# Router logits with the weights as the stationary operand, a third transpose bank, weight folding and variances on GpSimd, and steps in another order

## The chip, the cores and the metric

The kernel runs on one core of a Trainium2 chip. The metric is the device time of one execution in microseconds, from the first to the last instruction of the core and the little that lies around them. Matrix products run on TensorE (PE in the rows; PEld is its weight load), elementwise work on VectorE (DVE), ScalarE (ACT) and GpSimd (POOL), and SyncE (SP) issues most DMAs. Each engine works through its own instructions in order; between engines only semaphores order the work.

## The reference

Four images of 2048 tokens with 256 channels. Each row is normalised; the result xn goes through a linear attention block without softmax and through a mixture of 16 experts with a fixed capacity of 512 tokens; both are added to xn.

```python
xn = _layernorm(x)
# attention: h = layernorm(xn)*w + b; q, k, v = h @ qkv_w.T + qkv_b
attn = einsum('btc,bsc->bts', q, k) / sqrt(C)
o = einsum('bts,bsc->btc', attn, v) @ proj_w.T + proj_b          # plus its residual xn
# experts: all 8192 rows of xn
score = softmax(xf @ Wg + bg); gate = max(score); idx = argmax(score)
pos = running count of earlier tokens with the same idx           # kept if pos < 512
h = relu(buf @ W1 + b1); y = h @ W2 + b2                          # per expert, 512 slots
out = where(keep, y[idx, pos] * gate, 0)
x = xn + (xn + o) + out
```

## The kernel before

**Front part.** Rows lie 128 to a tile, 16 tiles (8 pairs) to an image. Since the attention has no softmax, an image needs only its Gram matrix G of the doubly normalised rows z, and one 256x256 matrix M = A G B, with A and B folded once from the attention weights. For each pair `transposes(b, k)` turns z into a PSUM bank, ACT rounds it to `zT_hi` (`save_hi`) and DVE keeps the rest as `zT_lo` (`low_zT`); `gram` adds the pair to G; `logits` multiplies it by the router weights; later `out_pair` multiplies it by M and DVE adds the result to x (`sum_pair`). I call the loop in which image b is transposed stage b: stage 0 (image 0: transposes, gram, logits), stage 1 (image 1 the same, while `chain_mirror`, `chain_t`, `chain_m` make M of image 0), stage 2 (output of image 0 beside image 2), stage 3 (output of image 1 beside image 3), then the Gram matrix of image 3 and the outputs of images 2 and 3.

**What sets the order.** The order is written out by hand, one list of steps per engine. A step that waits holds up all that stands behind it on its engine. The loads come in SP's order.

**Statistics.** `stats` (DVE, `bn_stats`, L1032) and `variances` (eleven short DVE operations, L1040 to L1052) work on groups of tiles (`GROUPS`); `roots` takes the square root on ACT, `scales` makes the factors on DVE, then `normalise` makes z, three pairs on DVE (L1070), the others on ACT (L800).

**Folding.** `fold_dots` and `fold_scale` (DVE, L1093 and L1097) take twelve products of a 128x256 weight tile with the norm's bias or weight together with their sums; `fold_shift` makes a shift, GpSimd subtracts it from the tiles (L428), and TensorE multiplies them (`fold`, L604 and L608).

**Routing.** The logits of a tile are 32 columns, 16 of the rounded weights and 16 of their rest: four matmuls with the tile's zT as stationary operand (L574, L575). DVE finds maximum, choice, count and place (`route_logits` to `route_records`), TensorE the counts of the rows above (`prefix`), and GpSimd scatters one record per token to a table in HBM (L441, 64 scatters of 128). Images 0 to 2 are one unit each, image 3 is two. SP reads the table back (L364) when all scatters have landed; GpSimd gathers the rows of expert 0 and 1 by it (L469), DVE normalises them (L1208), TensorE turns them (`xn_transposes`, L732).

**Experts.** 16 experts, two in each pass of a loop: hidden layer (L747 to L749, 48 matmuls of 512 columns), transposes for the next expert, output layer (L765 to L767), then a scatter of the sums to the output.

SP issues the last loads and stores of the front part in this order; the first wait holds back all that follows:

```python
sp.wait_ge(meta_scattered, NB * J * 16)
sp.dma_start(rec[:]..., table...).then_inc(rec_loaded, 16)
store(2, halves[1])
store(3, halves[0])
store(3, halves[1])
sp.wait_ge(w_lo_ready, PIECES)
load_weights(1)
```

## Time and profile before

| | us |
|---|---|
| median of 3 runs | 586.98 (585.20 to 587.26) |
| profiled execution, its own time | 587.75 |
| its span, first to last instruction | 586.0 |
| PE busy | 546.1 (93%) |
| PEld busy | 506.5 (86%) |
| DVE busy | 382.5 (65%) |
| ACT busy | 333.5 (57%) |
| POOL busy | 351.2 (60%) |
| mean granted TensorE clock | 0.958 of full |

Times in rows count from the start of the span. A row of the timeline is one instruction, or some alike; in brackets stands how long the engine had stood idle before it and what released it. Matmuls overlap, so the time that one costs is the distance between starts, not its duration. PEclk is TensorE's granted clock, 1.00 for 2.4 GHz and 0.50 for 1.2 GHz. The page's shares are means over the whole span; the front part (up to about 203 us) and the expert loop behind it have different limits, and are read apart.

### The profile page before, as it was taken

Reading aid. Unit: us, or ns where it says so; the run is one execution under the profiler, and the core shown is the slowest. Engines: PE = TensorE matmul, PEld = TensorE weight load, DVE = VectorE, ACT = ScalarE, POOL = GpSimd, SP = SyncE. Lnnn points to the kernel's source line nnn. Section 1 sums busy time; section 2 is a strip of 40 time slices with the busy share of each in tenths; the row PEclk is TensorE's granted clock in tenths of the full one; section 3 lists DMA queues with packets and bytes.
Section 4 is the critical chain, followed back from the end, with each engine's and each line's share of the span. In section 5 each row is a group of like instructions: output and inputs, shape, how many; then the busy total and the mean of one; then the engine's idle time right before and its main releaser. Section 6 shows DMA issues by size and latency. Waiting matters only on the chain.

```text
span 586.0 us, 10908 instructions
## 1 busy us (share of the span) xinstructions
PE 546.1 (93%) x3609; PEld 506.5 (86%) x3609; DVE 382.5 (65%) x867; ACT 333.5 (57%) x543; POOL 351.2 (60%) x402
## 2 busy tenths in 40 slices
PE   7698999999994599999999999999999999999992
PEld 6597989999994589989989899899899898998992
DVE  5875768686653466856857757668567576685740
ACT  1355556585464085674754945847649458476450
POOL 3022074724785568778677778677677686776212
PEclk9697979999998699999999999999999999999997
DMA  7800301062124366265363561651644625626101
GB/s 259 295 0 1 145 2 74 3 216 82 67 74 156 124 218 209 65 224 182 113 223 126 168 211 43 222 188 59 213 139 125 219 75 195 209 64 216 38 28 36
DMA packets 42076, 77.76 MB, mean 133 GB/s; under 512 B 9982, under 2 KB 29966, under 8 KB 40259
## 3 DMA queue, kind: packets, MB, share of 16 engines
q1 hardware_dynamic: 30786, 54.10, 26.8%
q0 software_dynamic: 11264, 23.34, 12.5%
q8 instruction: 14, 0.23, 0.2%
q14 instruction: 12, 0.09, 0.1%
HBM read 62.35 MB, written 17.04 MB: 135 GB/s over the span
## 4 chain that ended last, share of the span: by engine, by line
PE 77%; DVE 7%; issue 5%; POOL 4%; DMA 3%; ACT 1%; POOLq 0%; SPq 0%; DVEq 0%; ACTq 0%
PE bank L765 10%; PE bank L766 10%; PE bank L767 10%; PE bank L747 10%; PE bank L748 10%; PE bank L749 10%; POOL slot_records L441 4%; PE bank L556 3%; PE bank L732 2%; PE bank L546 2%; PE bank L575 2%; PE bank L557 2%; DVE st L1032 1%; PE bank L574 1%; DMA xs<-in_L_attn_x 1%
## 5 line engine op out<-in xcount | busy, mean ns | idle before, releaser
L869 ACT ACTIVATE relu<-bank,b1T 128x512 f32<-128x512 f32 x128 | 88.4, 691 | 134.6 <-PE bank L749 114.6
L765 PE MATMUL bank<-w_hi,hT_hi 128*128 128x256 f32 x512 | 146.2, 286 | 0.3 <-DVE hT_lo L1214 0.3
L766 PE MATMUL bank<-w_lo,hT_hi 128*128 128x256 f32 x512 | 144.9, 283 | 0.0
L767 PE MATMUL bank<-w_hi,hT_lo 128*128 128x256 f32 x512 | 144.8, 283 | 0.0
L1214 DVE TENSOR_TENSOR hT_lo<-relu,hT_hi 128x512 fp32r<-128x512 f32 x128 | 88.3, 692 | 85.2 <-ACT hT_hi L870 83.9
L441 POOL DMA_INDIRECT slot_records<-meta,dst x64 | 64.3, 1004 | 67.4 <-DVE meta L1182 48.9
L747 PE MATMUL bank<-xnT_hi,w_hi 128*128 128x512 f32 x256 | 100.0, 391 | 1.5 <-DVE xs L1200 1.5
L748 PE MATMUL bank<-xnT_lo,w_hi 128*128 128x512 f32 x256 | 99.8, 390 | 0.0
L749 PE MATMUL bank<-xnT_hi,w_lo 128*128 128x512 f32 x256 | 99.7, 389 | 0.0
L765 PEld LDWEIGHTS bank<-w_hi,hT_hi 128*128 128x128 f32 x512 | 98.2, 192 | 0.6 <-DVE hT_lo L1214 0.5
L766 PEld LDWEIGHTS bank<-w_lo,hT_hi 128*128 128x128 f32 x512 | 98.3, 192 | 0.0
L767 PEld LDWEIGHTS bank<-w_hi,hT_lo 128*128 128x128 f32 x512 | 98.2, 192 | 0.0
L469 POOL DMA_INDIRECT xg<-in_L_attn_x,idx_x x64 | 85.0, 1328 | 18.1 <-issue 15.6
L483 POOL DMA_INDIRECT out<-res,idx_o x64 | 66.8, 1043 | 43.8 <-issue 20.8
L870 ACT ACTIVATE hT_hi<-bank,b1T 128x512 fp32r<-128x512 f32 x128 | 87.6, 684 | 0.0
L477 POOL DMA_INDIRECT res<-out,idx_o x64 | 68.5, 1070 | 20.0 <-issue 19.4
L1214 DVE TENSOR_TENSOR w_lo<-w,w_hi 128x1024 fp32r<-128x1024 f32 x64 | 74.2, 1218 | 0.5
L856 ACT ACTIVATE w_hi<-w 128x1024 fp32r<-128x1024 f32 x64 | 62.8, 1076 | 0.0
L457 POOL TENSOR_TENSOR gate<-ones 128x2 f32<-128x2 f32 x74 | 42.1, 568 | 31.4 <-DMA out<-res,idx_o 22.6
L747 PEld LDWEIGHTS bank<-xnT_hi,w_hi 128*128 128x128 f32 x256 | 48.1, 188 | 11.5 <-DVE xnT_lo L1214 1.7
L749 PEld LDWEIGHTS bank<-xnT_hi,w_lo 128*128 128x128 f32 x256 | 48.1, 188 | 10.1
L748 PEld LDWEIGHTS bank<-xnT_lo,w_hi 128*128 128x128 f32 x256 | 48.1, 188 | 9.3
(151 smaller groups left out, 943.9 us busy)
## 6 DMA issues: line engine op xcount, KB each, us to landing
w<-in_L_ffn_W SPq DMA_DIRECT2D x32, 1024.0 KB, 7.6
out<-xs SPq DMA_DIRECT2D x8, 1024.0 KB, 4.1
xs<-in_L_attn_x SPq DMA_DIRECT2D x6, 1024.0 KB, 8.7
xs<-in_L_attn_x SPq DMA_DIRECT2D x4, 512.0 KB, 7.5
b2b<-in_L_ffn_b SPq DMA_DIRECT2D x16, 128.0 KB, 5.6
slot_records<-meta,dst POOLq DMA_INDIRECT x64, 2.2
xg<-in_L_attn_x,idx_x POOLq DMA_INDIRECT x64, 6.2
res<-out,idx_o POOLq DMA_INDIRECT x64
```

Of the source, the lines that this page charges most:

```text
L441: nc.gpsimd.indirect_dma_start(out=table, out_offset=bass.IndirectOffsetOnAxis(ap=dst[b][:, j:j + 1], axis=0), in_=meta[b][:, j, :], in_of ...
L469: nc.gpsimd.indirect_dma_start(out=xg[q][:, s, :], out_offset=None, in_=xrows, in_offset=bass.IndirectOffsetOnAxis(ap=idx_x[q][:, s:s + 1] ...
L477: nc.gpsimd.indirect_dma_start(out=res[q][:, s, :], out_offset=None, in_=orows, in_offset=bass.IndirectOffsetOnAxis(ap=idx_o[q][:, s:s + 1 ...
L747: mm(h_ps[n % 4][:], w1_hi[q][:, c, cols], xnT_hi[:, c, :], start=(c == 0), stop=False)
L748: mm(h_ps[n % 4][:], w1_hi[q][:, c, cols], xnT_lo[:, c, :], start=False, stop=False)
L749: last = mm(h_ps[n % 4][:], w1_lo[q][:, c, cols], xnT_hi[:, c, :], start=False, stop=(c == KC - 1))
L765: mm(y, hT_hi[:, n, rows], w2_hi[q][:, n, :], start=(n == 0), stop=False)
L766: mm(y, hT_hi[:, n, rows], w2_lo[q][:, n, :], start=False, stop=False)
L767: last = mm(y, hT_lo[:, n, rows], w2_hi[q][:, n, :], start=False, stop=(n == HC - 1))
L869: nc.scalar.activation(relu[n % 2][:], h_ps[n % 4][:], ACT.Relu, bias=bias)
L870: nc.scalar.activation(hT_hi[:, n, :], h_ps[n % 4][:], ACT.Relu, bias=bias).then_inc(h_hi_ready, 1)
L1214: return v.tensor_tensor(lo, value, hi.bitcast(F32), ALU.subtract)
```

## The change

*Logits.* `wg2` grows to 128 columns (96 of them zero) and becomes the stationary operand. For four tiles at a time, four matmuls of 512 columns give the logits turned (`lt_ps`, 32 rows used); ACT copies them to SBUF (`save_lt`), and four transposes turn them back (`turn_logits`) into one bank for a whole image. `prefix` now writes the bank of the turned logits.

*Transposes.* For images 0 and 1 three PSUM banks take turns, then two as before. Folding uses the chain's bank.

*Statistics.* Groups are new: two, six and eight tiles for image 0, halves for image 1, whole images for 2 and 3. The variances of four groups go to GpSimd, in 14 operations. All z comes from ACT.

*Folding.* GpSimd makes the twelve products, DVE sums them with two reductions.

*Order.* Steps of PE, ACT and DVE are written in another order; the memsets of the gather buffers leave the scatter loop; the first expert's transposes stand behind all output pairs; ACT doesn't wait for the stores of images 2 and 3 ahead of the experts, and SP not for the cleared table. Some SBUF tiles share memory or lie elsewhere (`Mf` is `G`; so `save_gram` of the next image waits for `low_m`).

The diff, cut to its core:

```diff
-GROUPS = ((0, 0, 4), (0, 4, 8), (0, 8, J), (1, 0, JH), (1, JH, J), (2, 0, JH), (2, JH, J), (3, 0, JH), (3, JH, J))
+GROUPS = ((0, 0, 2), (0, 2, 8), (0, 8, J), (1, 0, JH), (1, JH, J), (2, 0, J), (3, 0, J))
+VAR_ON_POOL = (1, 2, 3, 4)
+VAR_ON_DVE = (0, 5, 6)
-    LOADS = [[slice(0, 4), slice(4, 8), slice(8, 12), slice(12, 16)]] + ...
+    LOADS = [[slice(0, 2), slice(2, 8), slice(8, 16)]] + ...
+        Mf = G
...
+        def tr_bank(b, k):
+            n = pairs_before(b, k)
+            if b < 2:
+                return (tr_ps + o_ps[0:1])[n % 3], n - 2
+            return tr_ps[(n + 1) % 2], n - 2 if n == 2 * PAIRS else n - 1
...  gpsimd
+            def variances(n):
+                pool.wait_ge(stats_ready, n + 1)
...
+                link(g.tensor_scalar(t[:, 4, js], var2[b][:, 0, js], EPS, None, ALU.mult))
+                g.tensor_tensor(var2[b][:, 1, js], t[:, 4, js], t[:, 5, js], ALU.add).then_inc(var_ready[n], 1)
...
+            def fold_products(os):
+                for o in os:
+                    nc.gpsimd.tensor_tensor(wbias[:, o, :], wqkv[:, o, :], nb_[:], ALU.mult).then_inc(fold_step, 1)
+                    pool.wait_ge(fold_step, 2 * o + 1)
+                    nc.gpsimd.tensor_tensor(wqkv[:, o, :], wqkv[:, o, :], nw[:], ALU.mult).then_inc(fold_step, 1)
+            variances(1)
+            variances(2)
+            pool.wait_ge(fold_w_loaded, 64)
+            fold_products(range(0, 3))
+            variances(3)
+            fold_products(range(3, 6))
+            for k in range(2):
+                add_xn(0, k)
             pool.wait_ge(shift_ready, 1)
...
+            variances(4)
+            for k in range(2, PAIRS // 2):
+                add_xn(0, k)
...
-                if u == len(UNITS) - 1:
-                    pool.wait_ge(g_done, NB)
-                    for q in range(2):
-                        nc.gpsimd.memset(xg[q][:], 0.0).then_inc(idx_copied, 1)
...  after the scatters
+            pool.wait_ge(g_done, NB)
+            for q in range(2):
+                nc.gpsimd.memset(xg[q][:], 0.0).then_inc(idx_copied, 1)
+            pool.wait_ge(o_done, (NB - 1) * PAIRS)
+            nc.gpsimd.memset(res[0][:], 0.0).then_inc(idx_copied, 1)
             pool.wait_ge(rec_loaded, 16)
...  tensor
+            def logits(b, n, prefixes=0):
+                if prefixes > 0:
+                    pe.wait_ge(prefix_read, prefixes)
...
+                    pe.wait_ge(lt_saved, PAIRS // 2 * b + n)
+                pe.wait_ge(zT_lo_ready, pairs_before(b, 2 * n + 2))
+                columns = slice(4 * n * P, (4 * n + 4) * P)
+                for c in range(KC):
+                    mm(lt_ps[:], wg2[:, c, :], zT_hi[b % 2][:, c, columns], start=(c == 0), stop=False)
+                    last = mm(lt_ps[:], wg2[:, c, :], zT_lo[b % 2][:, c, columns], start=False, stop=(c == KC - 1))
+                last.then_inc(lt_done, 1)
+            def turn_logits(b, n):
...
+                for j in range(4 * n, 4 * n + 4):
+                    last = nc.tensor.transpose(lg_ps[:, j * 2 * E:(j + 1) * 2 * E],
+                                               lgT[n % 2][:, (j - 4 * n) * P:(j - 4 * n + 1) * P], ident[0:2 * E, 0:2 * E])
...  stage 1, k = 2 to 4
-                if k == 2:
-                    fold()
+                if k == 2:
+                    turn_rows()
+                if k == 3:
+                    fold()
+                    prefix(0, 5)
+                if k == 4:
+                    chain_mirror(0)
...  stage 2
                 if k == 0:
-                    logits(1, PAIRS - 1)
+                    transposes(2, 0)
+                    logits(1, 3)
+                    gram(2, 0)
+                    out_pair(0, 0)
...
                 out_pair(3, k)
-                if k == PAIRS - 3:
-                    xn_transposes(0, 0)
+            xn_transposes(0, 0)
...  scalar
+            def save_lt(b, n):
+                act.wait_ge(lt_done, PAIRS // 2 * b + n + 1)
+                nc.scalar.activation(lgT[n % 2][:], lt_ps[0:2 * E, :], ACT.Copy).then_inc(lt_saved, 1)
...  stage 3, its first steps
+            roots(6)
+            normalise(3, 0)
+            normalise(3, 1)
+            save_gram(2)
+            save_hi(3, 0)
+            save_lt(2, 3)
...
-            for b in range(2, NB):
-                act.wait_ge(o_stored[b], 32)
...  vector
             def fold_shift():
+                dve.wait_ge(fold_step, 12)
+                link(v.tensor_reduce(sums[:], wqkv[:], AX, ALU.add))
...
+            def fold_bias():
+                link(v.tensor_reduce(dots[:], wbias[:], AX, ALU.add))
...  stage 0, from pair 3
+            low_zT(0, 3)
             stats(1, 4, JH)
             low_zT(0, 4)
+            stats(1, JH, 10)
             low_zT(0, 5)
             fold_shift()
             low_zT(0, 6)
+            scales(3)
+            fold_bias()
             low_zT(0, 7)
+            stats(1, 10, J)
...  end of stage 1
             low_zT(1, 7)
             low_m(0)
+            variances(5)
+            scales(5)
             low_zT(2, 0)
...  before the experts
+            for k in range(4, 6):
+                sum_pair(3, k)
+            low_weights(0, 0, range(PIECES // 2, PIECES))
+            sum_pair(3, 6)
+            sum_pair(3, 7)
             normalise_rows(0, 0, 0)
```

## Rows read from the trace of the kernel before

**Rows 1.** Busy time by stretch: us, busy per engine, PEclk, DMA share, GB/s.
```profile
79.10:86.10 7.00, 7.00 (x32) 6.64 (x33) 4.45 (x22) 2.69 (x8) 5.47 (x6) 0.56 0.03 2
...
214.50:576.00 361.50, 360.73 (x2372) 331.16 (x2370) 242.54 (x412) 225.74 (x334) 254.68 (x277) 1.00 0.44 146
```

**Rows 2.** Chain that ended last: start us, us, what, 180 to 203 us.
```profile
180.22 2.79 DMA slot_records<-meta,dst
...
183.03 2.91 DMA rec<-slot_records
...
191.13 2.75 DMA xg<-in_L_attn_x,idx_x
...
202.68 0.49 PE bank L747
```

**Rows 3.** Timeline of PE: start us, us, line, op, [idle before, releaser]; stage heads.
```profile
47.18 1.22 PE L556 MATMUL bank<-z 128*128 128x256 f32 x2 [2.53 <-ACT G L827]
...
79.09 0.39 PE L650 MATMUL bank<-M_hi,zT_hi 128*128 128x256 f32 x1 [1.36 <-DVE M_lo L1194]
...
118.96 0.36 PE L650 MATMUL bank<-M_hi,zT_hi 128*128 128x256 f32 x1
...
195.35 1.97 PE L732 MATMUL bank<-ident,xn 128*128 128x128 f32 x8 [13.39 <-DVE xn L1208]
```

**Rows 4.** Timeline of POOL, 138 to 186 us.
```profile
138.43 0.98 POOL L441 DMA_INDIRECT slot_records<-meta,dst  x1 [16.82 <-DVE meta L1182]
...
169.18 1.88 POOL L438 MEMSET xg<- 128x1024 f32 x2
...
186.00 0.19 POOL L463 CAST idx_x<-rec 128x4 uint32<-128x4 f32 x1 [4.14 <-DMA rec<-slot_records]
```

**Rows 5.** Timeline of PE, one pair of stage 2.
```profile
102.88 0.60 PE L556 MATMUL bank<-z 128*128 128x256 f32 x2
...
104.11 0.26 PE L574 MATMUL bank<-wg,zT_hi 128*128 128x32 f32 x1
...
105.00 0.37 PE L650 MATMUL bank<-M_hi,zT_hi 128*128 128x256 f32 x1
...
106.52 0.60 PE L546 MATMUL bank<-ident,z 128*128 128x128 f32 x4
106.95 0.60 PE L556 MATMUL bank<-z 128*128 128x256 f32 x2
```

**Rows 6.** Timeline of PE, hidden layer of an expert.
```profile
226.77 0.40 PE L747 MATMUL bank<-xnT_hi,w_hi 128*128 128x512 f32 x1
227.00 0.40 PE L748 MATMUL bank<-xnT_lo,w_hi 128*128 128x512 f32 x1
```

**Rows 7.** POOL by line, 0 to 215 us: busy us, mean ns, idle before.
```profile
L428 POOL TENSOR_SCALAR wqkv<-wqkv,shift 128x255 f32<-128x255 f32 x6 | 5.5, 928 | 26.2 <-DVE shift L1102 26.2
...
L420 POOL TENSOR_SCALAR xs<-xs,rp,nmr 128x256 f32<-128x256 f32 x8 | 4.3, 554 | 8.2 <-DVE z L1070 8.2
...
L457 POOL TENSOR_TENSOR gate<-ones 128x2 f32<-128x2 f32 x4 | 0.8, 190 | 0.6 <-POOL idx_x L463 0.2 <-POOL idx_o L463 0.2
```

**Rows 8.** Timeline of DVE, pair 3 of image 0.
```profile
30.02 0.69 DVE L1077 TENSOR_TENSOR zT_lo<-bank,zT_hi 128x512 fp32r<-128x512 f32 x1 [1.48 <-ACT zT_hi L809]
```

**Rows 9.** DVE by line and shape, 0 to 215 us.
```profile
L1146 DVE TENSOR_REDUCE r<-key 128x16 f32<-128x256 f32 x3 | 1.3, 420 | 0.1
...
L1146 DVE TENSOR_REDUCE r<-key 128x8 f32<-128x128 f32 x2 | 0.6, 286 | 0.1
...
L1032 DVE BATCH_NORM_STATS2 st<-xs 128x6 f32<-128x256 f32 x64 | 22.4, 410 | 5.8 <-DMA xs<-in_L_attn_x 5.5 <-DVE total L1157 0.2
```

**Rows 10.** Timeline of ACT in stage 3.
```profile
129.32 1.28 ACT L822 ACT_TABLE_LOAD   x1
...
130.93 0.58 ACT L809 ACTIVATE zT_hi<-bank 128x512 fp32r<-128x512 f32 x1
131.41 1.08 ACT L815 ACTIVATE xs<-xs,nmr,rp 128x256 f32<-128x256 f32 x2
```

More of the change, by code:

```diff
@@ L189, in split_weights @@
             w2_lo.append(sb(f"w2_lo{q}", [P, HC, C], F32R))
+        w1 = sb("w1", [P, KC, H])
+        w2 = sb("w2", [P, HC, C])
+        xg = two("xg", [P, S, C])
+        xn = two("xn", [P, S, C])
         split_weights(0)
@@ L329, in _ @@
             sp.dma_start(bgb[:], bg.rearrange("(a e) -> a e", a=1).to_broadcast([P, E])).then_inc(router_w_loaded, 16)
-            for n in range(1, 4):
+            for n in range(1, 3):
                 load_x(0, n)
@@ L495, in _ @@
             pool.wait_ge(o_done, NB * PAIRS)
-            for q in range(2):
-                nc.gpsimd.memset(res[q][:], 0.0).then_inc(idx_copied, 1)
-            copied[0] += 2
+            nc.gpsimd.memset(res[1][:], 0.0).then_inc(idx_copied, 1)
+            copied[0] += 1
             for b in range(NB):
@@ L1048, in variances @@
[L1048 to L1053 removed]
+                t = s1[b % 2]
```

512 lines of the change are left out of this document (260 added, 252 removed).

## The prediction

> **What bounds the kernel now.** I read the busy time by stage first. From 214.5 us on TensorE is busy 360.73 of 361.50 us at a clock of 1.00 [rows 1]: the sixteen experts are bound by TensorE, and the change leaves their instructions alone. So a gain can only be a shift of the first expert matmul, now at 202.68 [rows 2]. Next I followed the chain of waits back from it. The last record scatter lands at 183.0, the records are read back by 185.9, the first gather of token rows lands at 193.88 (191.13 + 2.75) [rows 2], and TensorE stands still for 13.39 us until 195.35, waiting for the normalised rows [rows 3]. Then I read GpSimd's timeline. Its first scatter of image 2 starts at 138.43 after 16.82 us of waiting for the records that DVE makes; from there it issues without a pause until the memset at 169.18, 24 scatters in 30.75 us, 1.28 us each [rows 4]. The end of the front part is therefore: the records of image 2 ready at about 137.7, then 32 scatters (41.0 us), a memset in their middle (1.9 us), and 14 us of round trips. The output pairs of images 2 and 3 finish under that queue. What sets the records of image 2 is how fast stages 0 to 3 run (stage b: the loop in which image b is transposed). So I ask how much earlier those records come, what is then taken out of the tail, and what the new steps put back.
>
> **Logits.** Now each pair costs 0.89 us (105.00 - 104.11), two pairs 1.78 [rows 5]. After: four 512-column matmuls, 0.23 each [rows 6], 0.92, and four turning transposes of 32 rows. The trace has none of 32 rows; four of 128 rows take 0.43 (106.95 - 106.52) [rows 5]. Lower bound near nothing, upper 0.43, which I take because the 128 loaded columns stay. Sum 1.35, a gain of 0.43 per two pairs. A stage now has seven pairs of logits (6.2 us) and gets three groups and four turns (2.8 + 1.7): 1.8 us less in each of stages 1 and 2.
>
> **Stage 0 and its fold.** DVE loses the dot products and scalings of the folded weights; GpSimd gets twelve two-input products of 128x256 and most variances. The nearest rows are GpSimd's one-input operations on 256 columns: 0.55 and 0.93 us [rows 7]. I take 0.75, the middle; for the upper bound I double the slower row, 1.86, since two inputs are read. Six of the products queue on GpSimd behind variances(3), and DVE waits for them in fold_shift with low_zT(0,6), scales(3), low_zT(0,7) queued behind it, so logits(0,3), the first z of image 1 and G wait too. Worked from the pair-3 subtraction at 30.02 [rows 8], if it stays there: 0.7 for it, four statistics at 0.35 (22.4 / 64) 1.4 [rows 9], fourteen short GpSimd operations at 0.19 2.7, six products 4.5 [rows 7], 39.3. Then fold_shift: a reduction over 1536 elements; 0.42 at 256 and 0.29 at 128 [rows 9] give 0.13 per 128, so 1.8, with two short ones 2.1; low_zT 0.6, scales 0.5, fold_bias 2.0, low_zT 0.6: 45.1. Logits 0.9, its copy 0.5, the copies of G 0.6: 47.1, where the first gram matmul of stage 1 now starts at 47.18, after 2.53 us of waiting for G [rows 3]. Pair 3 has fewer logits ahead of it, but pair 1 now waits for variances on GpSimd and for scales behind more statistics; if it comes 1.7 us sooner the head is 45.4. I take 46.3, a gain of 0.9. The three transpose banks and the smaller first load I cost at nothing: TensorE is not what is late here, the fold hides them.
>
> The GPSIMD Engine Reference of the Trainium skill (section Engine selection) speaks against this part: it gives elementwise work to VectorE, with GpSimd about twice as slow on two inputs. From its 4497 ns for 2048 elements (section Elementwise, side-by-side cycle accounting) 0.56 us is an estimate for 256 elements; by it the head of stage 1 would come 1.1 us earlier than by my 0.75; no row here shows it.
>
> **Stage 1 and the head of stage 2.** Stage 1 now runs from 47.18 to 77.7 (79.09 less the wait of 1.36) [rows 3], 30.5 us, and is to need 28.7: over at 75.0. But image 2 is now one group of 16 tiles: its variances and scales stand on DVE behind low_m(0), and transposes(2,0) stand ahead of everything else in TensorE's queue. From the end of chain_m(0), 2.1 us before the stage's end (0.43 + 1.23 + 0.43 [rows 5]): save_m, low_zT and low_m at 0.69 [rows 8] 2.1, eleven short operations 1.5 to 2.1 by GpSimd's 0.19 [rows 7], taken at 1.6, root and scales 0.6, normalising one pair 1.0 [rows 10], with waits of 0.4: 5.7. So transposes(2,0) at 78.6 after 3.6 us of standing still, where now it is 1.36. The first pair of stage 2 takes 7.0 us, at a clock of 0.56 [rows 1]; I keep that: 85.6 against 86.1. The rest goes from 32.9 (to 118.96 [rows 3]) to 31.1: stage 3 starts at 116.7, a gain of 2.3.
>
> **Stage 3.** The same regrouping: z(3,0) comes 4.4 us after transposes(2,7) (copy 0.5, subtraction 0.7, variances 1.6, root and scales 0.6, normalising 1.0), while TensorE has 1.23 + 0.43 + 1.52 = 3.2 of other work [rows 5]: 1.2 idle. ACT now has all eight normalisings of image 3 here plus the copies of logits. Up to pair 4 that is five more normalisings and three additions of x at 1.0, seven copies at 0.5 [rows 10], copies of G, mirror and T (1.4 by their columns) and the exponent (0.4) with its table (1.28 [rows 10]): 14.4 after z(3,0). With the subtraction and records (2.0) image 2's records come 19.1 after the stage's start; now it is 137.7 - 118.96 = 18.7. So 135.8, 1.9 earlier. The saving of logits is eaten here by ACT.
>
> **The tail.** The memset of 1.88 leaves the middle of the scatters [rows 4]; it and half of the res memset (2.8 together) now run while GpSimd waits 4.14 us for the records [rows 4], so they cost nothing, and 1.3 us more would be needed to show. Scatters end 1.9 + 1.9 = 3.8 earlier. SP then issues three stores and soon the weights of expert 1 ahead of the gather's landing, against two stores now: between nothing and another 2.75 us; I take 0.7, since the gather already lands in 2.75 beside two stores [rows 2]. Normalised rows: 3.1 earlier. From their transposes to the first expert matmul it is now 202.68 - 195.35 = 7.3 us, because out_pair(3,6), (3,7) and their sums stand behind the transposes; after, only eight transposes (1.97 [rows 3]), a copy (0.6) and the last subtraction (0.7) remain, 3.3: 4.0 gained. These matmuls start nearer to TensorE's standstill, and at 195.35 eight transposes take 1.97 where four take 0.43 [rows 3, 5], the half clock. Of the first expert's 48 matmuls between none and all may run so (0 to 11 us); I take the first six, 1.4.
>
> Sum: 1.9 + 1.9 - 0.7 + 4.0 - 1.4 = 5.7. The profiled execution took 587.75 (span 586.0); 582.0 follows. The median of the runs is 0.8 lower, so 581.3.
>
> **Rivals.** *Heads at full clock* (faster than forecast): the first pair of stage 2 costs 7.0 us at 0.56, about 3.1 of it clock [rows 1], and I left a stretch of the same kind in the head of stage 1. If heads 1 and 2 run full, 6 us more: 575. For it: fewer waits on one transpose buffer; against it: my longer idle times at the heads.
> *GpSimd as the bound* (no change): products at 1.86 put 6 x 1.1 = 6.7 us on stage 1's head: 588. Against it, no row of that size.
> *The gather behind the stores* (no change): should it queue behind all five megabytes instead of sharing, twice 2.75 us: 586.8.
> *Clock lost at the new waits* (slower): TensorE now stands still at transposes(2,0) and transposes(3,0) and before logits(0,3), and a head run low costs 3.1 us as above. With a further low stretch in stages 1, 2 and 3 and through the first expert it is 4 x 3.1 = 12.4: 594. It turns to slower from 8.6 us, three such stretches. For it: 1.36 us of standing still stood ahead of 79.09, and the stretch from there ran low [rows 1, 3]; against: the idle time that I find ahead of stage 3 is only 1.2, and most of these stretches are in the sum already. The skill's TensorE: Matmul & The Clock Gate (section What's actually happening) has the throttled state as the default that activity releases; the trace agrees at 79.10 with 0.56.
> *The logits don't matter*: stages bound by ACT and DVE throughout leave the tail's gain alone, about 2 us: 585.
>
> **Chances.** The forecast, 578 to 585: 0.47. Full clock 0.22, GpSimd as the bound 0.08, gather behind the stores 0.08, logits without effect 0.03, lost clock 0.12. A measurement of this kernel tells about 0.5% (2.9 us) from no change, so faster begins below 584.0: all of the full clock and 0.44 of the forecast, 0.66. Within: 0.03 of the forecast and the three cases at 585 to 588, 0.22. Slower: 0.12. The range 572.5 to 589.0 is 2.5 past the full clock's time and 1 past the slowest of the cases within; it leaves out the lost clock and the outer part of the full clock.
>
> **What would show it.** Right: stage 1's first gram at 45 to 47.5; fold products 0.6 to 0.9; a wait of TensorE for z of 3 to 4 us ahead of stage 2; image 2's first scatter at 135 to 138; no memset between scatters; first expert matmul 3.3 after the first xn transposes, at 194 to 197. Wrong: products over 1 us; a stage 3 in which TensorE rather than ACT is late; a gather that lands 5 us after its issue; a low clock through the first expert.

## The result, and the profile after

The changed kernel takes 589.79 us (median of 8 runs, 588.93 to 590.67) against 585.16 for the kernel before beside it, a ratio of 1.0071 with a 95% interval of 1.0054 to 1.0089: slower by 0.7%, where 581.3 and faster were forecast, and 0.8 us above the upper end of the range. The kernel before itself varies between 580 and 588 us from run to run, which is why the intervals below are some 0.3% wide to either side.

The profiled execution has a span of 588.5 us, 2.5 more than before. Its own time is 590.39, 0.6 above the median; the profiled one of before, 587.75, lies 2.6 above the median that stands here for it. So the two traces account for 2.6 of the 4.6 us between the medians; the other 2.0 lie in executions that no trace shows. TensorE's timeline of the changed kernel at the places that [rows 3] show of before (start, duration, line, operation, in brackets the idle time ahead and what ended it), with the first expert matmul and the transposes of the next expert's rows:

```profile
46.01 1.22 PE L613 MATMUL bank<-z 128*128 128x256 f32 x2 [1.10 <-ACT G L922]
...
79.28 1.11 PE L603 MATMUL bank<-ident,z 128*128 128x128 f32 x4 [3.90 <-ACT z L889]
...
116.07 0.39 PE L720 MATMUL bank<-M_hi,zT_hi 128*128 128x256 f32 x1
...
120.48 1.12 PE L603 MATMUL bank<-ident,z 128*128 128x128 f32 x4 [2.71 <-ACT z L889]
...
199.79 1.97 PE L820 MATMUL bank<-ident,xn 128*128 128x128 f32 x8 [13.93 <-DVE xn L1315]
...
203.18 0.79 PE L835 MATMUL bank<-xnT_hi,w_hi 128*128 128x512 f32 x1 [1.41 <-DVE xnT_lo L1321]
...
216.91 1.03 PE L820 MATMUL bank<-ident,xn 128*128 128x128 f32 x8
```

The transposes at 216.91 are the point from which nothing differs any more: from their start to the end of the span it is 371.6 us here and 372.2 before, where the same line reads

```profile
213.80 1.06 PE L732 MATMUL bank<-ident,xn 128*128 128x128 f32 x8
```

So the change lost 3.1 us ahead of this point. Until stage 3 begins, the changed kernel is where the forecast put it (116.07; forecast 116.7; before 118.96 [rows 3]). Then it falls back. GpSimd's timeline, to be laid beside [rows 4]:

```profile
139.23 0.97 POOL L494 DMA_INDIRECT slot_records<-meta,dst  x1 [17.27 <-DVE meta L1289]
...
179.32 0.97 POOL L494 DMA_INDIRECT slot_records<-meta,dst  x1 [0.30 <-issue]
180.28 1.87 POOL L501 MEMSET xg<- 128x1024 f32 x2
182.07 0.97 POOL L503 MEMSET res<- 128x1024 f32 x1
184.45 1.18 POOL L521 CAST idx_x<-rec 128x4 uint32<-128x4 f32 x1 [1.41 <-DMA rec<-slot_records]
...
190.61 1.01 POOL L527 DMA_INDIRECT xg<-in_L_attn_x,idx_x  x1 [0.30 <-issue]
...
197.65 0.98 POOL L554 MEMSET res<- 128x1024 f32 x1
```

Image 2's first scatter starts 0.8 later than before, not 1.9 earlier. The memsets have left the scatters and run while GpSimd waits for the records: the last scatter starts at 179.32, 0.9 earlier than before's 180.22 [rows 2]. But the copy of the indices, 0.19 before [rows 4], takes 1.18, and the last gather, issued at 190.61 (before 191.13), lands only when VectorE begins to normalise. Here are two lines of VectorE's timeline, then SyncE's DMA issues:

```profile
183.23 2.35 DVE L1321 TENSOR_TENSOR w_lo<-w,w_hi 128x1024 fp32r<-128x1024 f32 x2
...
196.93 1.85 DVE L1315 TENSOR_SCALAR xn<-xg,rec 128x256 f32<-128x256 f32 x1 [10.15 <-DMA xg<-in_L_attn_x,idx_x]
```

```profile
181.40 0.38 SPq L380 DMA_DIRECT2D rec<-slot_records  x1
181.82 5.31 SPq L335 DMA_DIRECT2D out<-xs  x3
187.18 0.82 SPq L338 DMA_DIRECT2D w<-in_L_ffn_W  x1
188.04 1.34 SPq L339 DMA_DIRECT2D w<-in_L_ffn_W  x1
```

From issue to landing the gather takes 6.32 us (190.61 to 196.93; before 2.75 [rows 2]), with three stores and both loads of expert 1's weights issued at 181.82 to 188.04; before, the weights followed at 204.62. Normalising takes 2.81 us for its four operations, before 1.38; the first of them, the second line of VectorE's, took 1.85 alone, until 198.78, and GpSimd's memset beside it (197.65) ended at 198.63. Two windows of busy time (the last three numbers: PEclk, DMA share, GB/s) show what TensorE's standstill does:

```profile
188.00:200.00 12.00, 0.21 (x1) 0.21 (x2) 2.81 (x4) 0.00 (x0) 9.10 (x13) 0.52 1.01 363
200.00:209.00 9.00, 7.59 (x22) 5.93 (x22) 2.08 (x3) 2.67 (x5) 6.79 (x9) 0.50 0.27 78
```

The first expert runs at the half clock until 209: from its first matmul to the next transposes 13.73 us, before 11.12 (213.80 - 202.68).

### The profile page after: what moved, and what is told of

It reads as the page before. It is cut to its first block, busy times and chain, and to the rows that moved or that the text cites. A ratio compares the mean times of both kernels' runs of the same rounds, so it can differ in the third digit from the quotient of the medians.

```text
span 588.5 us, 10661 instructions
## 1 busy us (share of the span) xinstructions
PE 540.5 (92%) x3481; PEld 493.0 (84%) x3481; DVE 372.0 (63%) x765; ACT 344.4 (59%) x563; POOL 370.3 (63%) x470
## 4 chain that ended last, share of the span: by engine, by line
PE 77%; POOL 6%; DVE 5%; issue 5%; DMA 3%; ACT 3%; POOLq 0%; SPq 0%; ACTq 0%
PE bank L853 10%; PE bank L854 10%; PE bank L855 10%; PE bank L835 10%; PE bank L836 10%; PE bank L837 10%; POOL slot_records L494 4%; PE bank L613 3%; PE bank L820 3%; PE bank L603 2%; PE bank L614 1%; DVE st L1142 1%; DMA xg<-in_L_attn_x,idx_x 1%; PE bank L630 1%; PE bank L631 1%
## 5 line engine op out<-in xcount | busy, mean ns | idle before, releaser
L835 PE MATMUL bank<-xnT_hi,w_hi 128*128 128x512 f32 x256 | 101.2, 395 | 1.4 <-DVE xnT_lo L1321 1.4
L527 POOL DMA_INDIRECT xg<-in_L_attn_x,idx_x x64 | 86.7, 1354 | 18.5 <-issue 16.7
L535 POOL DMA_INDIRECT res<-out,idx_o x64 | 65.8, 1029 | 18.7 <-issue 18.7
L835 PEld LDWEIGHTS bank<-xnT_hi,w_hi 128*128 128x128 f32 x256 | 48.8, 191 | 11.6 <-DVE xnT_lo L1321 1.8
```

Of the source, the lines that this page charges most:

```text
L527: nc.gpsimd.indirect_dma_start(out=xg[q][:, s, :], out_offset=None, in_=xrows, in_offset=bass.IndirectOffsetOnAxis(ap=idx_x[q][:, s:s + 1] ...
L835: mm(h_ps[n % 4][:], w1_hi[q][:, c, cols], xnT_hi[:, c, :], start=(c == 0), stop=False)
```

## The experiments

All start from the changed kernel unless said otherwise. In one table: first scatter of image 2, first gather issue, time from the last gather issue to the start of normalising, normalising itself, first expert matmul (the profiled executions), median time, and ratio to the kernel before run beside it.

| run | scatter | gather | landing | norm. | expert | us | ratio, 95% |
|---|---|---|---|---|---|---|---|
| before | 138.43 | 187.14 | 2.78 | 1.38 | 202.68 | 585.16 | 1 |
| changed | 139.23 | 186.59 | 6.32 | 2.81 | 203.18 | 589.79 | 1.0071 (1.0054-1.0089) |
| c1_changed_again | 138.16 | 184.72 | 7.10 | 2.00 | 201.27 | 589.48 | 1.0065 (1.0042-1.0088) |
| e1_low_back | 139.70 | 185.45 | 4.33 | 1.50 | 198.72 | 585.11 | 1.0006 (0.9971-1.0041) |
| e2_hold_load | 138.38 | 184.95 | 3.34 | 1.49 | 197.23 | 584.82 | 1.0014 (0.9978-1.0050) |
| e3_memset_later | 140.26 | 186.84 | 6.51 | 1.57 | 202.37 | 588.34 | 1.0066 (1.0039-1.0092) |
| e4_fill_tail | 138.55 | 185.13 | 7.62 | 1.49 | 201.18 | 587.01 | 1.0058 (1.0021-1.0095) |
| e5_split_groups | 136.78 | 184.13 | 6.16 | 2.95 | 200.69 | 588.16 | 1.0062 (1.0041-1.0083) |
| e6_dve_products | 136.97 | 184.33 | 6.27 | 2.85 | 200.91 | 587.58 | 1.0048 (1.0018-1.0077) |
| e7_fill_head | 139.38 | 186.76 | 7.30 | 1.82 | 203.34 | 588.33 | 1.0051 (1.0035-1.0067) |
| e8_old_logits | 145.24 | 193.97 | 8.49 | 1.38 | 211.90 | 599.15 | 1.0256 (1.0182-1.0329) |
| e9_early_logits | 138.87 | 185.82 | 7.10 | 2.02 | 202.39 | 589.06 | 1.0074 (1.0038-1.0109) |
| e10_tail | 139.59 | 186.94 | 3.26 | 1.38 | 198.31 | 583.45 | 0.9978 (0.9945-1.0010) |
| e11_all | 136.58 | 183.93 | 3.27 | 1.55 | 195.50 | 584.14 | 0.9989 (0.9955-1.0023) |
| e12_adds_on_pool | 138.29 | 185.00 | 6.48 | 2.63 | 201.55 | 588.78 | 1.0069 (1.0044-1.0094) |
| e13_all_fill | 139.26 | 188.17 | 2.78 | 1.39 | 199.08 | 582.48 | 0.9951 (0.9921-0.9981) |
| e14_before_order | 137.29 | 186.08 | 4.02 | 1.44 | 198.96 | 582.72 | 0.9964 (0.9936-0.9991) |
| e15_all_adds | 140.72 | 188.61 | 3.23 | 1.38 | 199.95 | 583.88 | 0.9991 (0.9966-1.0015) |
| e16_before_order_fill | 138.51 | 187.31 | 5.99 | 3.66 | 205.34 | 586.96 | 1.0013 (0.9977-1.0049) |
| e17_tail_no_stores | 139.61 | 185.93 | 5.11 | 1.38 | 199.16 | 583.10 | 0.9970 (0.9944-0.9995) |

c1 is the control: the changed kernel again.

> The changed kernel as it is, to have its time beside the others on one chip: 589.8 if chips don't differ, and 0.7% over the kernel before.

Its profiled run was the shortest of five, 1.2 us ahead already at the first gram matmul of stage 1 (44.77), so positions are compared below from that matmul on where the front part matters. The tail's shares differ too: the gather lands after 7.10 and not 6.32, normalising takes 2.00 and not 2.81, and from the first expert matmul to the next transposes it is 12.53 (201.27 to 213.80) and not 13.73. A difference of 1 us in one of these columns can therefore be chance. Times are compared by their medians; gains of 1 to 1.5 us (e3, e5, e7) are smaller than what the ratios to the kernel before can tell, and stand only with what the trace shows for them.

**The tail, one cause at a time.** e1 moves the VectorE step back behind the gathered rows; SyncE's load of expert 1, which waits for it, moves with it.

```diff
-            low_weights(0, 0, range(PIECES // 2, PIECES))
             sum_pair(3, 6)
...
             low_xnT(0)
+            low_weights(0, 0, range(PIECES // 2, PIECES))
```

> DVE takes the rest of expert 0's second weight again behind the transposed rows, as the kernel before did; SP, which waits for it, then issues the weights of expert 1 only about 13 us later. Theory (the tail eats the gain, because two megabytes of weights and a DVE operation stand in front of the gather): the copy of the indices takes 0.19 again and not 1.18, the last gather lands about 3.2 us after its issue and not 6.3, the first expert matmul comes 4 us earlier, at about 199, and the time falls by 3 to 4, to 586. Rival (the front part lost the time, at the waits for z ahead of stages 2 and 3): the tail only waits elsewhere, within 1 us of the 589.8 of the changed kernel.

e2 leaves VectorE alone and lets only SyncE wait:

```diff
             sp.wait_ge(w_lo_ready, PIECES)
+            sp.wait_ge(xg_loaded[0], 16 * S)
             load_weights(1)
```

> Only SP waits: the weights of expert 1 are issued when the rows of expert 0 have landed. DVE's order stays. Theory: the gather lands 3.2 us after its last issue and not 6.3, but the index copy keeps its 1.18, so the gain is 1 us smaller than with the DVE step moved back: 587. If the three stores alone hold the gather up, it still lands after 5 us or more and the time stays at 589 or above. Rival (front part): 589.8 too.

Both are 4.4 to 5 us faster than the changed kernel in its two measurements, more than the 3 to 4 of the theory; the front part is the same in both, so the rival is out for this share. Two details did not come: e1's gather takes 4.33 and not 3.2, and e2 is not 1 us slower than e1 but as fast (584.82 against 585.11). GpSimd's index copy and VectorE's normalising in e1:

```profile
184.30 0.19 POOL L521 CAST idx_x<-rec 128x4 uint32<-128x4 f32 x1 [1.34 <-DMA rec<-slot_records]
```

```profile
193.79 1.50 DVE L1315 TENSOR_SCALAR xn<-xg,rec 128x256 f32<-128x256 f32 x4 [6.66 <-DMA xg<-in_L_attn_x,idx_x]
```

The copy is back at 0.19. In e2 it still takes 0.64 and the short operation behind it 0.99, beside VectorE's subtraction of the low weights:

```profile
183.01 0.64 POOL L522 CAST idx_x<-rec 128x4 uint32<-128x4 f32 x1 [1.35 <-DMA rec<-slot_records]
183.80 0.99 POOL L516 TENSOR_TENSOR gate<-ones 128x2 f32<-128x2 f32 x1 [0.15 <-POOL idx_x L522]
```

```profile
182.38 2.35 DVE L1322 TENSOR_TENSOR w_lo<-w,w_hi 128x1024 fp32r<-128x1024 f32 x2
```

GpSimd's operation ends at 184.79, VectorE's at 184.73; in the changed kernel 185.63 and 185.58. GpSimd stands until VectorE is through. In e2 that costs 0.8 us on the way to the first gather (1.94 from the start of the copy, in e1 1.15), and the quicker landing (3.34 against 4.33) gives as much back, so their times do not show it. The landing fell from 6.3 to 4.3 and 3.3 without the weights: of the 3.5 us that it had lost, the two megabytes of weights took 2.0 to 3.0.

e3 holds the memset of the second output buffer back until the rows are normalised:

```diff
             pool.wait_ge(o_done, NB * PAIRS)
+            pool.wait_ge(xn_ready, 1)
             nc.gpsimd.memset(res[1][:], 0.0)...
```

> GpSimd clears the second buffer of output rows only when the normalised rows of expert 0 are made. Theory: the four normalising operations of DVE, 2.81 us in the changed kernel and 1.38 before, are stretched because that memset of 0.97 runs beside them; they take 1.4 again and the time falls by 1.4, to 588.4. Rival: they are stretched by the DMA traffic or by the gather's own descriptors, stay at 2.8, and the time stays at 589.8.

```profile
197.36 1.57 DVE L1316 TENSOR_SCALAR xn<-xg,rec 128x256 f32<-128x256 f32 x4 [9.55 <-DMA xg<-in_L_attn_x,idx_x]
```

Normalising took 1.57 beside the same DMA traffic, and the median fell by 1.1 to 1.5, as the theory said; the ratio (1.0066, the changed kernel's 1.0071 and 1.0065) does not show it. In the whole table normalising takes over 1.8 us where the memset runs beside it and 1.38 to 1.57 where not. (In e1 and e2 it came behind the normalising, in e4 all but 0.4 us of it ahead.) Wherever it overlaps one memset, it ends 1.1 us after it (199.74 and 198.63 in the changed kernel), about the time of its last three operations (1.38 for four).

e4 fills TensorE's standstill with products that nobody reads:

```diff
                 out_pair(3, k)
+            for _ in range(58):
+                mm(ch_ps[:], wg2[:, 0, :], zT_hi[1][:, 0, 0:4 * P], start=True, stop=True)
             xn_transposes(0, 0)
```

> 58 matmuls of 512 columns on old data, whose result nobody reads, fill TensorE's wait between the last output pair (185.7) and the transposes of the gathered rows (199.8). 58 x 0.23 is 13.3 us at the full clock. Theory: the half clock of 188.5 to 209.0 costs what lies in it: eight transposes at half the speed (1 us) and 5.8 us of the first expert's hidden layer (2.9); granted clock 1.00 from 186 on, and the time falls by 3 to 4, to 586. Rival: the first expert waits for the weights and for the rounding of its hidden layer anyway, so the clock is worth under 1 us: 589.

```profile
201.18 0.51 PE L835 MATMUL bank<-xnT_hi,w_hi 128*128 128x512 f32 x1 [1.57 <-DVE xnT_lo L1323]
...
212.24 1.03 PE L820 MATMUL bank<-ident,xn 128*128 128x128 f32 x8
```

From the first expert matmul to the next transposes 11.06 us, not 13.73. The median fell by 2.5 to 2.8, less than the theory's 3 to 4 but nearer to it than to the rival's under 1; by the ratio alone (1.0058) it would not show. The clock was a cost, not a sign of another wait.

**The front part.** e5 halves the groups of images 2 and 3 again:

```diff
-GROUPS = (..., (2, 0, J), (3, 0, J))
+GROUPS = (..., (2, 0, JH), (2, JH, J), (3, 0, JH), (3, JH, J))
```

with `variances` and `scales` of the first halves two pairs before a stage's end, and `roots` and the first normalisings ahead of the stage.

> Images 2 and 3 are again two groups of eight tiles each; the variances and scales of the first half stand ahead of save_m, and its first pairs are normalised before the stage begins. Theory (the regrouping cost time in the front part too): the waits for z of 3.90 us ahead of stage 2 and of 2.71 ahead of stage 3 go to under 0.5, the low clock behind them (3.4 us each) with them; the first scatter of image 2 comes 4 to 6 us earlier than 139.2, and the time falls by as much, to 585. Rival (ScalarE and VectorE set stages 2 and 3, TensorE only waits elsewhere): the first scatter stays within 1 us of 139.2 and the time within 1 us of the changed kernel.

The wait ahead of stage 3's transposes went (1.54 for M now stands ahead of its first output), that ahead of stage 2 did not (4.81: I had put the normalising behind round_m, which waits for M). So half of the edit was tried. From stage 3's first output to image 2's first scatter e5 needs 19.5 us (117.30 to 136.78) and the changed kernel 23.2, the scatter comes 2 us sooner counted from the first gram matmul of stage 1, and the time is 1.3 to 1.6 lower.

e6 gives six of the twelve fold products to VectorE:

```diff
             variances(3)
-            fold_products(range(3, 6))
...  vector
             low_zT(0, 5)
+            fold_products(range(3, 6))
             fold_shift()
```

> The last six of the twelve fold products go from GpSimd to VectorE. Theory (GpSimd's queue sets the head of stage 1): VectorE waited 5.86 us for them in fold_shift; six products of about 0.35 take 2.1 there, so the fold ends 3.5 us earlier, the first gram matmul of stage 1 comes at 42.5 and not at 46.0, and the time falls by 3, to 587. Rival: z of image 1 waits for variances(3), which GpSimd makes at the same time as now, and the gain at the head stays under 1 us: 589.

The first gram matmul came at 43.03, 3 us sooner, the first scatter at 136.97, and the time fell by 1.9 to 2.2: GpSimd's queue did set the head of stage 1, and about two thirds of it reach the end.

e7 fills TensorE's waits there, with 30 matmuls as in e4.

> 30 matmuls of 512 columns on old data stand in TensorE's waits at the end of stage 0 (20 ahead of the first transposes of image 1, 10 ahead of its first gram). Theory: the granted clock, low from 38.3 to 52.0 in the changed kernel, stays at 1.00 from 36 on; TensorE does the first 6 us of stage 1 in 3, and the time falls by 2 to 3, to 587. Rival: ScalarE and VectorE pace the head of stage 1, the clock is worth under 0.5 us there: 589.5.

Windows from 36 to 53 us, of the changed kernel and of e7 (third number from the end: PEclk):

```profile
36.00:46.00 10.00, 3.16 (x8) 1.89 (x8) 8.72 (x19) 3.73 (x9) 9.13 (x17) 0.62 0.00 0
46.00:53.00 7.00, 6.99 (x29) 6.01 (x30) 1.43 (x8) 2.61 (x6) 4.04 (x13) 0.57 0.00 1
```

```profile
36.00:46.00 10.00, 8.68 (x42) 6.61 (x41) 8.52 (x19) 3.56 (x9) 9.22 (x14) 1.00 0.00 0
46.00:53.00 7.00, 6.66 (x42) 5.72 (x40) 2.38 (x10) 3.26 (x8) 4.80 (x17) 1.00 0.01 4
```

The clock held, and the first scatter stayed at 139.38 (139.23); the filling itself overran and put the first gram matmul at 47.14. The median is 1.2 to 1.5 lower, between the two forecasts, but it did not come from the head: the first expert matmul is where it was (203.34; 203.18), and the trace gains its 0.9 us behind it (12.63 to the next transposes, not 13.73). For the head itself the rival holds.

e8 takes the new logits back, in the changed kernel's places: four matmuls of 32 columns a tile with zT as the stationary operand, no `save_lt`, no `turn_logits`.

> The logits are made as before (zT stationary, four matmuls of 32 columns a tile), in the changed kernel's places and bank; the copies to SBUF and the turning transposes are gone. The prediction's term: 0.43 us more of TensorE for each of the four groups of an image, so the first output of image 0 and the first of image 1 come 1.3 to 1.7 us later each, and the time rises by 3, to 592. Rival (the new logits save nothing on the path, since ScalarE gets their copies of 0.59 and the stages are bound by ScalarE and VectorE): the first scatter of image 2 stays within 1 us of 139, and the time within 1 of 589.5.

9.4 us slower: both were wrong. Its stage 1 is 3.0 us longer (first gram to transposes(2,0): 36.2 against 33.3), stage 2 2.9, and the gather lands after 8.49. But this run does not price the matmuls alone:

```profile
53.52 0.28 PE L631 MATMUL bank<-wg,zT_hi 128*128 128x32 f32 x1 [1.46 <-DVE key L1227]
```

e8 keeps the changed kernel's one bank for the logits of an image, where the kernel before has two in turn. So TensorE waits for VectorE to read the last image's logits, 1.46 us in stage 1 and 4.2 in three such waits; in neither of the two kernels does it wait for this. In stage 2 the granted clock is 0.91 for 0.95, some 1.7 us of the 2.9 as an estimate from these two clocks. The instructions themselves come out as the term has them: sixteen matmuls in 1.81 us (53.52 to 55.33), in the changed kernel four in 1.02 (54.16 to 55.18) and four turns in 0.36. So the new logits save about 0.4 us for four tiles, and the 9.4 us are not their worth.

**What paces stage 3.** e9 multiplies the last logits of image 2 ahead of the wait for z, and VectorE routes one pair sooner:

```diff
                 out_pair(1, k)
+                if k == 0:
+                    logits(2, 3)
                 transposes(3, k)
                 if k == 0:
-                    logits(2, 3)
-                if k == 1:
                     turn_logits(2, 3)
```

> In stage 3 alone the last logits of image 2 are multiplied ahead of the wait for z of image 3, copied right behind its first pair and turned behind the first transposes; VectorE begins to route image 2 one pair sooner. Theory (the records of image 2 are late since VectorE's chain of steps starts on the turned logits: 126.63 in the changed kernel, 122.95 before, though the stage began 2.9 earlier): the chain starts at 123, the first scatter of image 2 comes 3 to 3.6 us earlier than 139.2, and the time falls by 2 to 3, to 587. Rival (ScalarE's exponent and copies set the records): the first scatter stays within 1 us of 139.2 and the time at 589.5.

No gain. Here is VectorE's routing of image 2 (first step, place, last step) in its timeline, of the changed kernel, then of e9:

```profile
126.63 0.41 DVE L1235 COPY key<-bank 128x256 f32<-128x256 f32 x1
...
134.22 0.41 DVE L1271 TENSOR_TENSOR posm<-count,bank 128x256 f32<-128x256 f32 x1
...
138.20 0.26 DVE L1289 RECIPROCAL meta<-r 128x16 f32<-128x16 f32 x1
```

```profile
122.17 0.41 DVE L1236 COPY key<-bank 128x256 f32<-128x256 f32 x1
...
133.45 0.42 DVE L1272 TENSOR_TENSOR posm<-count,bank 128x256 f32<-128x256 f32 x1 [1.31 <-PE bank L655]
...
137.84 0.26 DVE L1290 RECIPROCAL meta<-r 128x16 f32<-128x16 f32 x1
```

Counted from the first gram matmul (46.01 and 44.89) it starts 3.3 us sooner and ends 0.8 later. Between, VectorE now waits, 1.31 us of it for the counts of the rows above, which TensorE makes in its own fixed order, and TensorE in turn waited 1.97 for a subtraction that the early routing had pushed back. In a list by hand, a step moved on one engine needs its partners moved on the others.

e12 takes four additions off ScalarE (`XN_ON_POOL` gets image 1's pairs 2 to 5, done between GpSimd's scatters).

> Of the changed kernel, four additions of x to its normalised self (image 1, pairs 2 to 5, two operations of 1.08 us together each) go from ScalarE to GpSimd, between the scatters of image 1 and those of image 2, where GpSimd stands still for 17 us. Theory (ScalarE paces stage 3: it has no idle time from 126 to 139): the records of image 2 come up to 4 us earlier, first scatter of image 2 at 136, time 587. Rival (VectorE's own chain of routing steps, some 13 us without a gap behind 125, sets them whoever makes the additions): first scatter within 1 us of 139, time 589.5.

```profile
138.29 1.02 POOL L494 DMA_INDIRECT slot_records<-meta,dst  x1 [13.30 <-DVE meta L1288]
```

Counted from the first gram matmul (44.96) that is 93.3 us, in the changed kernel 93.2. ScalarE does not set it.

**Together.** e10 has the tail's edits: e1, e3, 36 filling matmuls, and two stores ahead of the wait for the scatters:

```diff
+            store(2, halves[1])
+            store(3, halves[0])
             sp.wait_ge(meta_scattered, NB * J * 16)
...
-            store(2, halves[1])
-            store(3, halves[0])
```

> The tail's edits together: second half of the low weights behind the transposed rows (so that the load of expert 1 waits too), the stores of image 2's second and image 3's first half issued ahead of the wait for the scatters, the memset behind the normalised rows, 36 filling matmuls. Theory (these causes add): gather issued 1 us earlier, landed under 3 us after its last issue, normalising 1.4, clock 1.00 into the first expert; from the 585.1 of the first of these edits alone another 1 for the stores and 2.5 for the clock: 581.5. Rival (they share one cause, the standstill of TensorE, and don't add): 584 to 585.

583.45, between the two: 1.7 below e1, where the theory had 2.5 for the clock and 1 for the stores. The stores gave nothing: the gather lands in 3.26 and not 4.33, and GpSimd waits 2.94 for the records and not 1.34.

e17 does without the stores moved, with 40 filling matmuls ahead of the transposes and six behind:

> The changed kernel with the second half of the low weights moved back, the memset behind the normalised rows, 40 and 6 filling matmuls, and the stores where the change has them. Theory (the early stores gave nothing, 1.5 us later records against 1.1 us quicker gather): within 1 us of the 583.5 with them, less what the six matmuls save where the clock still fell: 582 to 583. Rival (the early stores were worth 1 to 2 us): 584.5 or more.

583.10, as the theory said but for 0.1. The tail alone is worth 6.4 to 6.7 us by the medians, 5.6 to 5.9 by the ratios (0.9970 against 1.0065 and 1.0071).

e11 adds e6, e9 and e5 (with the normalising ahead of round_m):

> The same, with six fold products on VectorE, the groups of images 2 and 3 halved (normalised ahead of the stage, in front of round_m) and the last logits of image 2 early. Theory (the front part sets when the scatters of image 2 start, the tail follows it): first scatter of image 2 at 132 to 134, and another 4 to 6 us below the tail's edits alone: 576. Rival (the scatters of the last two units or the output pairs then end last): 579 to 581.

Both were wrong: the first scatter comes at 136.58, and though the first expert matmul comes 2.8 us sooner than in e10, the time is no better. e13 is the same with 38 and 6 filling matmuls.

> The kernel with all edits, with 38 filling matmuls in place of 36 and six more between the transposes of the gathered rows and the first expert matmul. Theory (its gain of 3 us in the front part was given back to the half clock that was granted from about 195 to 201, at 0.43 us a matmul for 0.23): granted clock 1.00 from 185 on, the second expert's transposes at 206.6 and not at 209.4, the time 2.7 lower, 581.4. Rival (the first expert waits for weights or buffers there, the clock only shows it): within 1 us of 584.1.

First expert matmul and next transposes, in e11, then in e13:

```profile
195.50 0.79 PE L836 MATMUL bank<-xnT_hi,w_hi 128*128 128x512 f32 x1 [1.57 <-DVE xnT_lo L1332]
...
209.38 1.04 PE L821 MATMUL bank<-ident,xn 128*128 128x128 f32 x8
```

```profile
199.08 0.50 PE L836 MATMUL bank<-xnT_hi,w_hi 128*128 128x512 f32 x1 [0.16 <-DVE xnT_lo L1334]
...
210.10 1.03 PE L821 MATMUL bank<-ident,xn 128*128 128x128 f32 x8
```

13.88 us against 11.02, for 36 or 38 plus 6 fillings: the half clock is gone from the first expert, and the median is 1.7 lower (the theory had 2.7). In the profiled execution, the longest of e13's, the transposes come no sooner, since there the first scatter starts 2.7 later than in e11 and GpSimd waits 3.96 for the records and not 2.94. So the half clock took 2.9 us of e11, and with it gone e13 is 1.0 below e10: about a third of the front part's 2.8 arrives by the medians. e13 is 0.5% faster than the kernel before (0.9951, 0.9921 to 0.9981), the best ratio of the study.

e15 is e13 with e12's additions on GpSimd.

> The run with all edits and more filling, and the four additions on GpSimd. If ScalarE paces stage 3, the first scatter of image 2 comes 2 to 4 us earlier than 136.6 and the time goes to 578 to 580; if VectorE does, it is that of the run without the additions moved, within 1 us.

1.4 us slower than e13, which neither had, first scatter at 140.72. Freeing ScalarE gains nothing, and the move has costs of its own: GpSimd's additions (120.47 to 124.78) lie beside VectorE's short steps, of which some take 0.53 to 0.59 us and not 0.17, and VectorE's routing takes 15.5 us with waits for TensorE (in e13 14.6).

**One part alone, on the kernel before.** e14 puts its transposes of the gathered rows behind all output pairs, and the sums ahead of normalising.

```diff
                 out_pair(3, k)
-                if k == PAIRS - 3:
-                    xn_transposes(0, 0)
+            xn_transposes(0, 0)
```

> The kernel before, with one thing of the change alone: the transposes of the first expert's rows stand behind all output pairs, and their sums ahead of normalising. The rest of the low weights, and so the load of expert 1, stay behind. By the prediction's term for this, from the transposes to the first expert matmul 3.3 us in place of 7.3, and 1.4 lost to the clock and up to 1 to the third store: 1.6 to 2.6 us less than the kernel before, 583.5. Rival (the half clock takes all of it): no change.

```profile
198.96 0.79 PE L747 MATMUL bank<-xnT_hi,w_hi 128*128 128x512 f32 x1 [1.41 <-DVE xnT_lo L1213]
...
212.86 1.03 PE L732 MATMUL bank<-ident,xn 128*128 128x128 f32 x8
```

582.72, a ratio of 0.9964 (0.9936 to 0.9991): 1.9 less than the kernel before beside it (584.57), as the term has it. In the profiled run, its longest, the first expert matmul came 2.6 us sooner counted from the first scatter, and the half clock (13.90 from there to the next transposes; before 11.12) took all of it back. Its other nine runs are 3 to 7 us shorter, at a higher mean clock.

e16 adds 42 and 6 filling matmuls to that.

> The kernel before with the order of the tail as the change has it, and 42 filling matmuls ahead of the transposes of the gathered rows and six behind them. Theory (the order gained 2.6 us at the first expert matmul and the half clock in the first expert took it back, 13.9 us from there to the next transposes against 11.1): clock 1.00 from 185 on, 11.0 us there, 2.8 less than with the order alone: 580. Rival (the filling delays the transposes or the sums as much as it gives): 582.5 to 583.

Inconclusive. Its runs lie between 581.0 and 590.2 and the profiled one is the longest: there the gather landed 6 us after its issue, the memsets (two here) stretched normalising to 3.66, TensorE stood 5.45 us past the filling, and the half clock came back. Why the gather was late without the weights was not found.

## Why the prediction was wrong, point by point

**What held.** The bound (from the transposes at 216.91 on the two kernels differ by 0.6 us). The products on GpSimd, 0.72 to 0.74 for the forecast 0.75. The first gram matmul at 46.01 for 46.3, though by offsetting errors: the twelve products ended at 36.4 and not 39.3, since the statistics ahead of them came sooner, and the way from there took 9.6 us and not 7.8. Stage 1 (29.4, forecast 28.7), transposes(2,0) at 79.28 behind 3.90 of waiting (78.6, 3.6), stage 3 at 116.07 (116.7). The memsets out of the scatters cost nothing beside the wait for the records. The logits' 0.43 for four tiles (1.81 against 1.02 + 0.36 in e8 and the changed kernel). From the first transposes of the gathered rows to the first expert matmul 3.39 us (3.3).

**What failed**, in the order of the sum, forecast and then measured against before:

| term | forecast | measured |
|---|---|---|
| image 2's first scatter | -1.9 | +0.8 |
| scatters and what waits for them, to the first gather issue | -1.9 | -1.35 |
| landing of the gather | +0.7 | +3.5 |
| normalising | 0 | +1.4 |
| its transposes to the first expert matmul | -4.0 | -3.9 |
| clock in the first expert | +1.4 | +2.6 |
| sum | -5.7 | +3.1 |

The measured column goes by the changes of one interval each (139.23 to 186.59, 190.61 to 196.93, and so on). Forecast and result lie 8.8 us apart, 2.8 of it in the landing and 2.7 in the first scatter.

*The landing* is the largest miss, and the first step that failed. The prediction saw that three stores and soon the weights would go out ahead of the gather's landing, and mis-sized them: it gave the term bounds of nothing and 2.75, from the landing beside two stores, and took a quarter of that, 0.7. Measured were 3.5, above its own upper bound. What stood ahead of the gather was five megabytes in place of two. By the table, the last gather lands after 2.8 to 3.3 us where one or two stores stand behind the record load, 3.3 to 6.0 with three, 6.2 to 8.5 with three and the weights. My own rival, the gather behind the stores at +5.5, was nearer with a chance of 0.08. The weights were there because `low_weights`, moved ahead, released SyncE's next wait.

*Two terms were missing.* The index copy under VectorE's subtraction (1.0 us; without it the second term would be -2.35), and the memset under VectorE's normalising (1.4). Both are one thing: GpSimd and VectorE in SBUF at the same time. The Trainium skill states it on its page SBUF — State Buffer (section SBUF: two separate sides): the pair of ports that both use is held by one of them for a whole instruction, against a VectorE operation in a two-port mode, or against one with two SBUF inputs where GpSimd's operation reads SBUF. The trace agrees for the copy: it ended 0.05 us behind VectorE's subtraction of two SBUF inputs, at 185.63 and 185.58. For the memset it agrees only in the end, 198.63 ahead of VectorE's 198.78: VectorE's operation is recorded 0.72 us ahead of the memset and is held all the same, and no row shows its mode. The prediction moved both steps and asked of neither what it would meet.

*Stage 3* is the second step that failed, with 2.7 us: the right wait with the wrong size, and the wrong engine behind it. TensorE stood 2.71 us at transposes(3,0) and not 1.2, and the half clock followed (0.57 from 120 to 124, before 1.00). I then let ScalarE count the time to image 2's records; e12 shows that it does not. (The prediction's list of ScalarE's steps adds up to 14.6 and not to 14.4, which matters little.) VectorE's list does: 11.6 us from the first routing step to the last without a gap, in the changed kernel (126.63 to 138.20) as in e5 (124.19 to 135.75). Before, the same list began at 122.95, 4.0 after the stage's first matmul, here 10.6 after it: the whole-image group puts variances, scales, the wait and the low clock in front of it, and the logits come turned. With the groups halved (e5) it begins 6.9 after, and the stage is as long as before, 19.5. That ScalarE is the cause fell; that the grouping is, rests on e5.

*The clock* fell at two of the slower rival's places where it had not before, in stage 3 and for 5.8 us of the first expert; stage 2's head ran low for 3.4 us only (from 79.28 to 82.70 at 0.50; before, 7.0 us at a mean of 0.56 [rows 1]). By e4 the first expert's stretch was expensive, 2.6 us where the sum has 1.4; by e7 the one at stage 1's head was not. What those of stages 2 and 3 cost was not tested.

Of the signs for right, the first gram matmul, the products, the wait ahead of stage 2, the scatters without memsets and the 3.3 came; image 2's first scatter (139.23) and the first expert matmul (203.18) did not come where it has them. Of the four signs for wrong, two came: a gather 5 us after its issue, and a low clock in the first expert, until 209.

## What to carry to other kernels

A step that is moved ahead carries with it everything that waits for its semaphore: follow each increment to the queue it releases, and ask what that queue then puts in front of the transfer on the critical path. A gain in front of a TensorE-bound loop arrives only if TensorE does not stand still on the way; some filling matmuls in the last wait were worth 2.5 to 2.8 us here, and without a few more of them a front part 2.8 us shorter gained nothing (e11). To take one part of a change back, take its buffers back too: e8 charged the old logits with waits for a bank that the kernel before does not have. Short GpSimd operations on a critical round trip want VectorE quiet beside them.

## What the runs showed of the hardware

- Two runs with nearly the same idle times ahead of the first expert were granted different clocks there. In e11 TensorE's fillings ended 1.21 us ahead of the transposes and another 1.57 us stood behind them, and the first expert ran at 1.2 GHz from about 195 to 201 (0.43 us a matmul); in e10, with 1.01 and the same 1.57, it ran at 2.4 GHz throughout (0.23).
- In 34 runs of the kernel before on one chip the mean granted clock lay between 0.958 and 0.974, and the time followed it: 586.2 to 587.2 us at 0.958, 583.5 to 585.3 at 0.964 and 0.965, 580.3 to 581.9 at 0.971 to 0.974. The steps are about as large as what one head costs at the half clock (3.1 us, the prediction's estimate from [rows 1]), in a kernel whose code doesn't change; whether it was a head, and which, the runs don't show.
- Two GpSimd memsets of 128x1024 beside four VectorE operations of 128x256 took these from 1.38 to 3.66 us, one that overlapped them by 0.7 us or more to between 1.8 and 2.95.
